# Block attention and a routed FFN: closer scatters, scores of two heads in one copy, projection one head earlier

## The diff under test

The first rows of x are loaded from ACT's queue instead of as the third load of SP's, and the projection weights are loaded ahead of w_qkv. The scores of two heads are computed together at heads 1, 3, 5 and 7, side by side in one PSUM bank, and ACT copies both with one instruction of 256 columns. The projection of the previous group stands at head 4, the fifth step, instead of head 5. Scatters of the last two groups follow each other without memsets (`apart`) and without the store of early slot 2 between them, which comes after. On DVE the end of early slot 3 comes ahead of the work on the table, `early_rest` (five small operations) after the tile counts, and the ends of slots 4 and 5 move accordingly.

```diff
--- before.py
+++ after.py
@@ -227,7 +227,7 @@
 
         ps = ctx.enter_context(nc.psum_tensor("ps", [P, 8, 512], F32))
         x_ps = [ps[:, 2 * i:2 * i + 2, :] for i in range(2)]
-        a_ps = ps[:, 4, 0:GT // NC]
+        a_ps = [ps[:, 4, i * (GT // NC):(i + 1) * (GT // NC)] for i in range(2)]
         t_ps = ps[:, 5, :]
         o_ps = ps[:, 6, 0:TG * NC * VW]
         h_ps = [ps[:, 2 * i:2 * i + 2, :] for i in range(2)]
@@ -267,10 +267,9 @@
 
         @block.sync
         def _(sp):
+            xt = xf.rearrange("(t p) d -> p t d", p=P)
+            sp.dma_start(proj_bd[:, 0, :], proj.rearrange("h k f -> (h k) f")).then_inc(l_attn, 16)
             sp.dma_start(wqkv_sb[:, :, :], w_qkv.rearrange("(j r) d -> r j d", j=3)).then_inc(l_attn, 16)
-            sp.dma_start(proj_bd[:, 0, :], proj.rearrange("h k f -> (h k) f")).then_inc(l_attn, 16)
-            xt = xf.rearrange("(t p) d -> p t d", p=P)
-            sp.dma_start(x_all[:, 0:TG, :], xt[:, 0:TG, :]).then_inc(l_x0, 16)
             sp.dma_start(cT[:, :], c_cols).then_inc(l_c, 16)
             sp.dma_start(wmod_sb[:, :], wmod).then_inc(l_mod, 16)
             sp.dma_start(wo_sb[:, :], w_out).then_inc(l_gate, 16)
@@ -542,13 +541,9 @@
             build_ids(NG - 2)
             build_ids(NG - 1)
             put_early(1)
-            for t in range(TG):
-                scatter(NG - 2, [t])
-                apart()
-            put_early(2)
-            apart()
+            scatter(NG - 2)
             scatter(NG - 1)
-            for s in range(3, EARLY):
+            for s in range(2, EARLY):
                 put_early(s)
                 apart()
             with pool.Fori(EARLY, WHOLE - RING + 1, RING) as s:
@@ -561,6 +556,7 @@
         @block.scalar
         def _(act):
 
+            nc.scalar.dma_start(x_all[:, 0:TG, :], xf.rearrange("(t p) d -> p t d", p=P)[:, 0:TG, :]).then_inc(l_x0, 16)
             act.wait_ge(l_c, 16)
             nc.scalar.activation(ecT[:, :], cT[:, :], ACT.Exp, scale=-1.0).then_inc(c_exp, 1)
 
@@ -585,7 +581,15 @@
                 act.wait_ge(s_a, H * g + h + 1)
                 if h % HH == 0 and not first:
                     act.wait_ge(s_av, 2 * g + h // HH - 1)
-                nc.scalar.copy(a_sb[:, h // HH, h % HH, :, :], a_ps.rearrange("p (t s) -> p t s", t=TG)).then_inc(s_asb, 1)
+                nc.scalar.copy(a_sb[:, h // HH, h % HH, :, :], a_ps[h % 2].rearrange("p (t s) -> p t s", t=TG)).then_inc(s_asb, 1)
+
+            def keep_pair(g, h, first):
+
+                act.wait_ge(s_a, H * g + h + 2)
+                if h % HH == 0 and not first:
+                    act.wait_ge(s_av, 2 * g + h // HH - 1)
+                nc.scalar.copy(a_sb[:, h // HH, h % HH:h % HH + 2, :, :].rearrange("p q t s -> p (q t s)"),
+                               ps[:, 4, 0:2 * (GT // NC)]).then_inc(s_asb, 2)
 
             def keep_hT(g, first):
                 act.wait_ge(s_xt, g + 1)
@@ -655,10 +659,10 @@
                 for h in range(H):
                     def older():
 
-                        if h < 2 and prev:
-                            keep_a(g - 1, h + 6, first2)
-                        if h >= 2 and now:
-                            keep_a(g, h - 2, first)
+                        if h == 1 and prev:
+                            keep_pair(g - 1, 6, first2)
+                        if h % 2 == 1 and h > 1:
+                            keep_pair(g, h - 3, first)
 
                     if h == 3 and prev2:
                         keep_h2T(g - 2)
@@ -811,16 +815,20 @@
                     mm(x_ps[h % 2][:, j, :], mix_hi[:, j, h, :], lo, start=False, stop=False)
                     mm(x_ps[h % 2][:, j, :], mix_hi[:, j, h, :], hi, start=False, stop=True).then_inc(s_x, 1)
 
-            def scores(g, h):
+            def scores(g, h, wait=True):
                 pe.wait_ge(s_phi, 2 * (H * g + h + 1))
-                if not (isinstance(g, int) and g == 0 and h == 0):
+                if wait and not (isinstance(g, int) and g == 0 and h == 0):
                     pe.wait_ge(s_asb, H * g + h)
                 for t in range(TG):
                     for c_ in range(NC):
                         at = t * P + c_ * BLK
-                        last = mm(a_ps[c_ * BLK:(c_ + 1) * BLK, t * BLK:(t + 1) * BLK],
+                        last = mm(a_ps[h % 2][c_ * BLK:(c_ + 1) * BLK, t * BLK:(t + 1) * BLK],
                                   phi[:, h % 4, 1, at:at + BLK], phi[:, h % 4, 0, at:at + BLK], start=True, stop=True)
                 last.then_inc(s_a, 1)
+
+            def scores_pair(g, h):
+                scores(g, h)
+                scores(g, h + 1, wait=False)
 
             def apply_values(g, half, first):
                 pe.wait_ge(s_asb, H * g + HH * (half + 1))
@@ -930,17 +938,17 @@
                         values(g)
                     if h == 3 and prev2:
                         gate(g - 2)
-                    if h == 5 and prev:
+                    if h == 4 and prev:
                         if prev2:
                             pe.wait_ge(s_lgs, g - 1)
                         project_out(g - 1)
                     if h == 7 and prev2:
                         pe.wait_ge(s_x2, g)
                         rank(g - 2)
-                    if h < 2 and prev:
-                        scores(g - 1, h + 6)
-                    if h >= 2:
-                        scores(g, h - 2)
+                    if h == 1 and prev:
+                        scores_pair(g - 1, 6)
+                    if h % 2 == 1 and h > 1:
+                        scores_pair(g, h - 3)
                     if isinstance(g, int) and g == 0:
                         if h < B:
                             setup_rows(h)
@@ -1550,8 +1558,9 @@
             position_own(NG - 1)
             position_sum(NG - 1)
             position_out(NG - 1, False)
-
-            early_rest()
+            scale_add(3, 3, 0)
+            add_bias(4, 4)
+
             v.tensor_tensor(cnt[:, :], carry[:, :], region0[:, :], ALU.subtract).then_inc(s_tab, 1)
             v.tensor_scalar(last_row[:, 0:E], carry[:, :], -float(P), None, ALU.add).then_inc(s_last, 1)
             dve.wait_ge(s_tab, 1)
@@ -1559,8 +1568,9 @@
                             tiles128[:, :].unsqueeze(1).broadcast_to([P, E, NT]), ALU.is_gt).then_inc(s_tab, 1)
             dve.wait_ge(s_tab, 2)
             v.tensor_reduce(nt[:, :], full[:, :, :], AX.X, ALU.add).then_inc(s_tab, 1)
-            scale_add(3, 3, 0)
-            add_bias(4, 4)
+            early_rest()
+            scale_add(4, 4, 0)
+            add_bias(5, 5)
             dve.wait_ge(s_tab, 3)
             dve.wait_ge(s_ta, 12)
             dve.wait_ge(s_last, 1)
@@ -1576,8 +1586,6 @@
             dve.wait_ge(s_tab, 6)
             v.tensor_tensor(past[:, :, :], slot_no[:, 0:LATE].unsqueeze(2).broadcast_to([P, LATE, E]),
                             endt[:, :].unsqueeze(1).broadcast_to([P, LATE, E]), ALU.is_ge).then_inc(s_tab, 1)
-            scale_add(4, 4, 0)
-            add_bias(5, 5)
             scale_add(5, 5, 0)
             dve.wait_ge(s_tab, 7)
             for i in range(2):
```

## What the kernel has to compute

```python
mod = (silu(c) @ wmod).reshape(4, 6, 1, 128)          # sa, ca, ga, sb, cb, gb per batch
h = layernorm(x) * (1 + ca) + sa                      # x: 4 x 1024 x 128
qkv = h @ w_qkv.T                                     # 8 heads of 16, blocks of 32 rows
qp = elu(q @ proj) + 1; kp = elu(k @ proj) + 1        # 128 features per head
kv = kp.T @ v                                         # within each block of 32 rows
out = (qp @ kv) / (qp . kp.sum(rows) + 1e-8)
x = x + ga * (out @ w_out.T + b_out)
h = layernorm(x) * (1 + cb) + sb
gates = softmax((h @ w_red) @ wg_n.T); idx = argmax(gates)   # top 1 of 8 experts
y = gelu(h @ w1[idx] + b1[idx]) @ w2[idx] + b2[idx]          # 128 -> 512 -> 128
x = x + gb * y * gates[idx]
```

## Where the time went without the edit

| | |
|---|---|
| time, median of 3 runs | 307.58 us (306.33 to 308.17) |
| profiled execution | 306.85 us, span 304.5 us |
| PE busy | 270.0 us (89%) |
| DVE busy | 233.9 us (77%) |
| ACT busy | 225.1 us (74%) |
| POOL busy | 165.7 us (54%) |
| chain by engine | PE 50%, DVE 16%, ACT 9%, issue 7%, unknown queue 3% |

### Profiler output for the unedited kernel

One profiled execution on the slowest core, in us unless ns is written; L12 is line 12 of the kernel. 1 busy time (PEld: TensorE's weight loads), 2 busy tenths in 40 slices (PEclk: granted clock), 3 DMA queues, 4 the chain that ended last, 5 costly groups with the idle time before them and its releaser, 6 DMA issues.

```text
span 304.5 us, 11379 instructions
## 1 busy us (share of the span) xinstructions
PE 270.0 (89%) x3952; PEld 216.1 (71%) x3953; DVE 233.9 (77%) x772; ACT 225.1 (74%) x516; POOL 165.7 (54%) x193
## 2 busy tenths in 40 slices
PE   8999799999999999999999978989655999999970
PEld 3666676677777777777777656687655999999970
DVE  3797879979979979979979969898951576666650
ACT  1688799899879889889889858857823667676740
POOL 7004244552583783784783751876886564455551
PEclk9999999999999999999999999999895999999995
DMA  6999500000010010010010020414452344444400
GB/s 148 303 348 304 137 5 2 2 2 4 2 54 28 31 54 28 28 54 29 28 54 28 31 105 4 157 54 125 153 176 86 99 117 128 126 114 119 136 27 0
DMA packets 16238, 26.13 MB, mean 86 GB/s; under 512 B 2607, under 2 KB 11059, under 8 KB 16192
## 3 DMA queue, kind: packets, MB, share of 16 engines
q1 hardware_dynamic: 12896, 17.10, 20.0%
q0 software_dynamic: 3296, 8.41, 7.7%
HBM read 15.32 MB, written 10.64 MB: 85 GB/s over the span
## 4 chain that ended last, share of the span: by engine, by line
PE 50%; DVE 16%; ACT 9%; issue 7%; another core or an unknown queue 3%; POOL 2%; ACTq 1%; POOLq 0%; DVEq 0%
PE ps L885 11%; PE ps L913 9%; DVE phi L1179 8%; PE ps L810 6%; PE ps L812 4%; PE ps L811 4%; PE ps L821 4%; ACT ebuf L577 3%; PE ps L835 3%; ACT ebuf L581 2%; DVE h L1248 2%; PE ps L864 2%; PE ps L843 2%; PE ps L858 2%
## 5 line engine op out<-in xcount | busy, mean ns | idle before, releaser
L1179 DVE SCALAR_TENSOR_TENSOR phi<-ps,ebuf 128x512 f32<-128x512 f32 x128 | 82.0, 681 | 18.9 <-ACT ebuf L581 17.2
L577 ACT ACTIVATE ebuf<-ps 128x1024 f32<-128x1024 f32 x64 | 65.6, 1025 | 13.8 <-PE ps L812 13.3
L581 ACT ACTIVATE ebuf<-ebuf 128x512 f32<-128x512 f32 x128 | 74.4, 636 | 0.1
L810 PE MATMUL ps<-hT_hi,mix_lo 128*128 128x512 f32 x128 | 58.4, 456 | 8.8 <-DVE phi L1179 5.5
L635 ACT ACTIVATE gT<-ps,b_cols 128x128 f32<-128x128 f32 x156 | 44.7, 368 | 17.7 <-issue 9.5
L812 PE MATMUL ps<-hT_hi,mix_hi 128*128 128x512 f32 x128 | 50.7, 396 | 0.0
L811 PE MATMUL ps<-hT_lo,mix_hi 128*128 128x512 f32 x128 | 50.6, 395 | 0.0
L913 PE MATMUL ps<-w_sb,gT 128*128 x312 | 43.6, 284 | 4.1 <-issue 3.2
L913 PEld LDWEIGHTS ps<-w_sb,gT 128*128 128x128 f32 x312 | 39.5, 199 | 5.5 <-issue 5.4
L527 POOL DMA_INDIRECT out<-yo,tok x27 | 27.3, 1011 | 25.4 <-issue 15.2
L458 POOL DMA_INDIRECT sorted_rows<-rec,pos x32 | 32.6, 1019 | 8.4 <-issue 6.6
(11 more groups left out here) (208 smaller groups left out, 469.4 us busy)
## 6 DMA issues: line engine op xcount, KB each, us to landing
rin<-sorted_rows SPq DMA_DIRECT2D x39, 192.5 KB
w1b<-in_L_ffn_w SPq DMA_DIRECT2D x1, 2048.0 KB, 14.0
sorted_rows<-pad_rec SPq DMA_DIRECT2D x9, 192.5 KB, 5.7
w1b<-in_L_ffn_b SPq DMA_DIRECT2D x1, 512.0 KB, 6.4
sorted_rows<-rec,pos POOLq DMA_INDIRECT x32
out<-yo,tok POOLq DMA_INDIRECT x27
wmod_sb<-in_L_wmod SPq DMA_DIRECT2D x1, 384.0 KB, 3.9
x_all<-in_L_attn_x SPq DMA_DIRECT2D x1, 256.0 KB, 3.1
```

The costliest lines, as they stand in the source:

```text
L577: nc.scalar.activation(ebuf[:, h % 2, :, :], x_ps[h % 2], ACT.Relu, scale=-1.0).then_inc(s_neg, 1)
L581: nc.scalar.activation(ebuf[:, h % 2, j, :], ebuf[:, h % 2, j, :], ACT.Exp, scale=-1.0).then_inc(s_exp, 1)
L810: mm(x_ps[h % 2][:, j, :], mix_lo[:, j, h, :], hi, start=True, stop=False)
L1179: v.scalar_tensor_tensor(out=phi[:, h % 4, j, :], in0=x_ps[h % 2][:, j, :], scalar=0.0, in1=ebuf[:, h % 2, j, :], op0=ALU.max, op1=ALU.add ...
```

## On the chip

Run time went up by 0.71%.

The changed kernel takes 309.27 us (median of 13 runs, 308.04 to 311.67) beside 307.21 us for the kernel before in the same runs (305.59 to 308.17). The ratio is 1.0071, with a 95% interval of 1.0046 to 1.0096: 0.7% slower, where 303.5 us had been forecast.

What follows compares the result with a forecast made beforehand. No single engine was taken to set the pace: PE, DVE and ACT share the limit in the middle groups. 307.6 - 2.3 - 1.7 - 0.1 = 303.5 us, range 299.5 to 308.0.

Steps and rivals of the forecast that it cites:

- Closer scatters: End part: eighth of the last scatters starts at 221.1, 3.3 us earlier; half again counted, a gain of 1.7 us.
- A pair of copies: Middle groups, ACT's score copies: 0.14 us saved per pair, 4.5 us over 32 pairs, half counted, 2.3 us.
- Joining two batches of products: PE's score products, middle groups: saves part of the idle ahead of every second batch (12.9 us in all); no own size.
- The projection one head earlier: Middle groups: only evens out PE's load, counted as nothing.
- The strongest way to a slower kernel: Odd heads: exponentials delayed 0.3 us, 28 times, end part gaining nothing: about 311 us; chance of over 0.5% slower 0.13.
- The first load of x a microsecond sooner: Start of the kernel: meets PE folding the weights, so 0.2 us gained at most; 0.1 us in the sum.

## Review

### Why the prediction was wrong

The main cause: both halves of the change, forecast as gains, cost time. Closer scatters in the end part, with DVE's new order of work, made the kernel before 0.61% slower by themselves (1.0061, 1.0032 to 1.0090); POOL's share of that, memsets between the scatters removed and a store moved behind them, was 0.33% (1.0033, 1.0008 to 1.0059). The scores of two heads computed and copied together made it 0.42% slower by themselves (1.0042, 1.0018 to 1.0065). The whole change measured 0.71%.

What holds in both places by the traces is that TensorE's results are held up while POOL issues indirect scatters 1.27 us apart. The change put eight of them in a row where memsets had kept the first four 1.7 us apart, and it put 64 products in one piece where the last group has three such scatters in a row. That this distance matters is shown: four memsets that put the last group's scatters 2.3 us apart took the changed kernel from 1.0071 to 0.9997 of the kernel before, and the kernel before to 0.9925 (0.9899 to 0.9952). That it is also what makes the pair dear is argued from single traces and not shown by the times, as the last paragraphs of this section say.

- **A pair of copies was to save 0.14 us of ACT's time, 4.5 us over 32 pairs, and half of that, 2.3 us, was to reach the time.** The first term that was mis-sized. The durations were right (a copy of 256 columns took 367 ns, 0.39 had been estimated), but they are not what a copy costs ACT. Its record overlaps the next one's: in the kernel before a copy starts at 188.67 us and the exponential behind it at 188.82, so it takes 0.15 us of ACT's time. The copy of a pair starts at 188.44 and the exponential at 188.71, 0.27 us. ACT's timeline before, then after:

```profile
188.67 0.26 ACT L588 COPY a_sb<-ps 128x128 f32<-128x128 f32 x1
188.82 1.17 ACT L581 ACTIVATE ebuf<-ebuf 128x512 f32<-128x512 f32 x2
```

```profile
188.44 0.37 ACT L591 COPY a_sb<-ps 128x256 f32<-128x256 f32 x1
188.71 1.15 ACT L577 ACTIVATE ebuf<-ebuf 128x512 f32<-128x512 f32 x2
```

So the saving is 0.03 us a pair, about 1 us over 32, and ACT's busy time fell by 0.4 us in all instead of 4.5. The term should have been 0.2 to 0.5 us.
- **Joining two batches of products was to save part of the idle ahead of them.** It did: 12.9 us of idle ahead of their weight loads became 7.0 us. It came back as ACT's wait for features (13.3 to 17.5 us). The middle groups take 22.4 us each as before: 89.5 us for four, 89.8 us after, 90.0 us with only the pair.
- **The projection one head earlier was to bring nothing.** Right as far as can be measured: pair and projection together 1.0033, the pair alone 1.0042, intervals overlapping.
- **Closer scatters were to bring the end of a wait 3.3 us forward, and half of that, 1.7 us, was to reach the time.** The step that failed outright: the scatters did come 3.2 us closer together, and the term had the wrong sign (0.33 to 0.61% slower, 1.0 to 1.9 us). The profile of the kernel before puts 6.08 us of the end part down to a queue that it can't name, and this was read as a wait that ends with the scatters. It does not. In the kernel before the last scatter starts at 224.48 us and the wait ends at 231.5; from 226.8 to 231.5 us the only packets that move are the 96 of three stores. DMA queues of the kernel before in that stretch (queue, packets, MB, share):

```profile
q0 software_dynamic: 96, 0.20, 13.5%
```

It is a wait for products of PE: what ACT copies at 231.52 us is the turned rows of a slot, which PE's records have at 223.85 us. With the end part alone changed it is one wait of 10.17 us on ACT instead of two of 8.6 us together, and PE's clock is at 0.50, the lower of its two levels (1.2 GHz), from 220 to 232 us. In the whole changed kernel the nameless wait begins at 217.5 us, in the middle of the scatters, instead of at 225.4. From 220 to 224 us PE, DVE and ACT have no instruction at all while POOL goes on issuing, and the clock is 0.50 from 224 to 232 us.
- **The strongest way to a slower kernel was to be the wait for doubled products at odd heads, 0.3 us at 28 heads.** The direction came true and the place did not. In the middle groups, whose scatters are not in a row, the pair cost about 0.1 us a group (90.0 instead of 89.5 us for four). In the trace with only the pair the last group took 1.5 us more. The kernel before has 32 products in one piece there, and 32 more a head later; with the pair all 64 come together, in bursts from 178.2 to 181.9 us, with the clock at 0.65 from 180 to 184 us.
- **The first load of x a microsecond sooner was to bring 0.2 us at most.** The features' source of the second group is copied at 28.64 us in both traces, so it brought nothing. The Trainium skill, DMA: Bandwidth & Descriptors, section "Issuing engines are not separate DMA queues", says that starting transfers on several engines saves only the issuing time. This trace agrees: the load of x took 3.3 us from issue to landing on ACT's queue and 3.1 us on SP's, and the first copy that depends on it came at 9.74 us instead of 9.57.

That the bursts in the last group come from the scatters' distance, and neither from the pair as such nor from new code, is shown by the changed kernel with those scatters spaced: there the 64 products ran in 0.83 us in one piece and the expert part began at 192.75 us instead of 195.94. That this hitch was no property of the change is shown by the same memsets in the kernel before, which made it 2.3 us faster (306.71 to 304.42 us).

What is not shown is that the pair's 0.42% is this hitch made dearer. By single traces the pair costs 1.5 us in the last group beside close scatters, and the whole change 0.24 us beside spaced ones. But spacing is worth the same 0.7% to both kernels, so the change still costs 0.73% between the two spaced kernels (each of these ratios is known to about 0.25% to either side). And the traced execution with only the pair lost 1.4 us up to the expert part and was still 0.7 us shorter in all than the one of the kernel before, because it went 2.1 us faster from there to the end. Where the pair's 0.42% arises in a typical execution is open.

Also open: by which path the scatters hold PE up. It was not the fetching of instructions: in the changed kernel no packet of an instruction queue started from 177 to 184 us, nor from 219 to 228 us. In the end part it was not separated whether the scatters do it or also the loads of rows and the stores beside them; in the last group no such loads run. And it is open what DVE's new order adds to the end part's loss, and what spacing all scatters of the end part would give, which wasn't tried.

### What to carry to other kernels

A short copy between two longer instructions costs an engine the distance between the starts around it, not its mean duration: read it from the timeline, and check it against the engine's busy time. Before filler between software-issued scatters is taken out, look for places where such scatters already stand close and see what the other engines' products do there; here four memsets of 0.54 us, on an engine that then stood idle for over 9 us, were worth 0.75%. Where a wait is put down to a queue without a name, its length says nothing of which work ends it: look at what the queues move in that stretch and at whose result the waiting engine reads.

### What the runs showed of the hardware

- Three indirect scatters 1.27 us apart, 128 rows of 1,540 bytes each, cut a row of 64 independent 32x32 products into a first piece of 39 and bursts of 1 to 16, with 0.46 to 0.54 us between them; at 2.3 us apart there were no gaps. The Trainium skill, SBUF — State Buffer, section "Who interferes with whom", says that a DMA never contends with a compute engine. These runs do not show which path it is, but they do show that issuing such DMAs close together delays TensorE, and the measurement decides.
- PE's records can run ahead of what others see. In the changed kernel the products of slot 4 end in the records at 217.4 us; the trace has the signal that they are done at 227.01 us, and DVE, which waits for them and for nothing that came later, adds their bias at 227.10 us. The Trainium skill, Perfetto Trace Analysis, section "Summary: the profiler window per engine type", has a matmul's reported end as an estimate; here it was 9.6 us early. Whether the products started late or ran long the trace does not say. The release of the waiting engine is the better clock.
- Standing still is paid twice. In the changed kernel PE's records show no product from 218.8 to 227.5 us, the granted clock was 0.90 in the stretch from 220 to 224 us and 0.50 from 224 to 232 us, and eight products that take 1.06 us at full clock took 1.92 us.
